# A four-layer graph network: one hidden unit a group moves to ScalarE, root and weights go by pairs of groups, and the product tiles use seven PSUM banks

## Chip, core and metric

One NeuronCore of a Trainium2 chip runs the whole kernel. The metric is the device time of one execution in microseconds, the median of several runs. The engines are called PE (TensorE), DVE (VectorE), ACT (ScalarE), POOL (GpSimd) and SP (SyncE, here it only issues transfers).

## What is computed

Input are 64 graphs of 128 nodes with 128 features and a dense weighted adjacency matrix of 128x128 for each. Four layers follow one another, each with a layer norm, a relu and a residual. Layers 0, 2 and 3 are a handful of 128x128 products per graph. Nearly all time goes to layer 1, which forms a vector for every ordered pair of nodes:

```
hi = x @ W1[:H];  hj = x @ W1[H:]
h  = relu(hi[:, :, None, :] + hj[:, None, :, :] + b1)      # 128 x 128 x 128 per graph
y  = layernorm(h @ W2 + b2) * gamma + beta
out[b, i] = sum over j of adj[b, i, j] * y[b, i, j]
```

## The kernel before, in words

In layer 1 a *unit* is one node j of a graph (one 128x128 tile of h, then one 128x128 tile Z = h @ W2 in PSUM). Eight units are a *group*, 16 groups (`GPG`) a graph, 1024 groups in all. Each group passes through every engine:

- **Hidden tile.** With a = hj + b1 kept negated (`NAT`) and b = hi (`BT`), max(b, -a) is relu(a + b) - a, and the missing a @ W2 comes in through PE. POOL forms seven of the eight tiles of a group (`pool_hidden`, L374), DVE one (`hidden`, L631). They go into `HID`, a ring of four groups, so POOL waits until PE has read the group four before.
- **Product.** PE fills one PSUM bank with four units (a *quad*): one bf16 product of 512 columns (L836) adds a @ W2 + b2, then four fp32 products follow (L842), each of which the trace shows as two instructions. The ring has `BANKS = 8` banks. Before it fills bank number j (counted through, two per group) PE waits in L836 until DVE has summed bank j - 8, by the semaphore `summed`. At the end of a bank it raises `z_ready`.
- **Squares.** ACT squares each Z with a sum along the row (`squares`, L486: an ACTIVATE and an ACTIVATION_READ_ACCUMULATOR each) into `VAR`, and takes one root of eight values per group (`deviation`, L478). The root of group g - 1 is placed between the two quads of group g.
- **Sum.** DVE takes the reciprocal (`inverse`, L636), multiplies with the adjacency (`weights`, L640) and then adds w * Z into `UP` unit by unit (`sums`, L654; L650 for the first four of a graph). At the end of a graph a reduce folds four partial sums into one (`keep_u`, L661).

The order on DVE for group g is: reciprocal of g, the second quad of g - 1, weights of g, hidden tile of g + 4, first quad of g. ACT, POOL, PE and DVE each run an own instruction loop (`Fori`) over 48 groups (`BODY`), 21 turns (`ITERS`) after 16 groups written out. Nothing but semaphores ties them together. SP loads the next graph's copies (`NATS`, `BTS`, `ADJS`, `AROWS`) three graphs deep.

Of the kernel before, what the change touches and what calls it, by code (L numbers as in the profile page):

```python
# [43 lines left out]
BANKS = 8  # L44
GRING = 3
BODY = GRING * GPG
# [7 lines left out]
POOL_UNITS = 7  # L54
DVE_UNITS = UG - POOL_UNITS
# [3 lines left out]
def gnn_stack(nc, x, adj, nodemask, w0, b0, w1, b1, w2, b2, gamma, beta, theta, bias2,  # L59
# [3 lines left out]
    with ExitStack() as ctx:  # L63
# [9 lines left out]
        NAT = sb("NAT", [P, GRAPHS * P])  # L73
        BT = sb("BT", [P, GRAPHS * P])
# [13 lines left out]
        B1 = sb("B1", [P, 1]); NB1 = sb("NB1", [P, 1]); B31 = sb("B31", [P, 1])  # L88
# [3 lines left out]
        GAMR = sb("GAMR", [P, P])  # L92
        DIAGE = sb("DIAGE", [P, P])
# [28 lines left out]
        UP = share(3 * SLOTS * CW, GRING * QUAD * P).rearrange("p (h u l) -> p h u l", h=GRING, u=QUAD)  # L122
        AROWS = sb("AROWS", [P, GRING, QUAD * P], BF16)
        NATS = sb("NATS", [P, GRING, P]); BTS = sb("BTS", [P, GRING, P]); ADJS = sb("ADJS", [P, GRING, P])
        VAR = sb("VAR", [P, RING, UG]); STD = sb("STD", [P, RING, UG])
        RSTD = sb("RSTD", [P, RING, UG]); W = sb("W", [P, RING, UG])

        PS = ctx.enter_context(nc.psum_tensor("PS", [P, 8, 512], F32))

# [33 lines left out]

        def gslot(k):
            return (HEAD + k) // GPG % GRING
# [41 lines left out]
        hid_ready = sem("hid_ready"); pool_hid = sem("pool_hid"); z_ready = sem("z_ready")  # L207
        squared = sem("squared"); std_ready = sem("std_ready"); rstd_ready = sem("rstd_ready")
        weight_ready = sem("weight_ready"); summed = sem("summed"); u_kept = sem("u_kept")
# [22 lines left out]
        def _(sp):  # L232
# [39 lines left out]
            def load_graph(b, h):  # L272
                sp.dma_start(NATS[:, h, :], NAT[:, bass.ds(b * P, P)]).then_inc(staged[h], 16)
                sp.dma_start(BTS[:, h, :], BT[:, bass.ds(b * P, P)]).then_inc(staged[h], 16)
                sp.dma_start(ADJS[:, h, :], adj[bass.ds(b, 1)].rearrange("b n f -> n (b f)")).then_inc(staged[h], 16)
# [3 lines left out]
            for b in range(GRING):  # L279
                load_graph(b, b)  # L280
            sp.wait_ge(a_stored[0], 16 * ROUNDS)
            for b in range(GRING):
                load_rows(b, b)
# [7 lines left out]
            def next_graph(b, h):  # L291
                wait_apart(sp, summed, b * P - (GRING - 1) * P)
                load_graph(b, h)
                load_rows(b, h)

            with sp.Fori(1, GRAPHS // GRING) as t:
                for h in range(GRING):
                    next_graph(t * GRING + h, h)
            for b in range(GRAPHS // GRING * GRING, GRAPHS):
                next_graph(b, b % GRING)  # L300
# [22 lines left out]
        def _(pool):  # L323
# [4 lines left out]
            pool.wait_ge(const_step, 2)  # L328
            nc.gpsimd.affine_select(out=IDENT[:], in_=IDENT[:], compare_op=ALU.not_equal, fill=1.0, base=0,
                                    pattern=[[-1, P]], channel_multiplier=1).then_inc(ident_ready, 1)  # L330
            for t in range(PARTS):
                pool.wait_ge(const_step, 2 + t)
                nc.gpsimd.affine_select(out=SEL[:], in_=SEL[:], compare_op=ALU.not_equal, fill=1.0, base=-QUADS * t,
                                        pattern=[[-1, QUADS]], channel_multiplier=1).then_inc(const_step, 1)
# [34 lines left out]
            def pool_hidden(g, k):  # L369
                if first_unit(k) == 0:  # L370
                    wait_apart(pool, staged[gslot(k)], turn(g, k) * 48 + 48)
                for u in range(DVE_UNITS, UG):
                    i = first_unit(k) + u
                    ins = nc.gpsimd.tensor_scalar(HID[:, slot(k), u, :], BTS[:, gslot(k), :], BIG,  # L374
                                                  NATS[:, gslot(k), i:i + 1], ALU.min, ALU.max)
# [17 lines left out]
            def scale_u(n, c, k):  # L393
# [5 lines left out]
                nc.gpsimd.tensor_tensor(H[c][:], chunk(NAT, n), rows4(GAMR), ALU.mult).then_inc(u_scaled, 1)  # L399
# [15 lines left out]
        def _(act):  # L415
# [11 lines left out]
            act.wait_ge(pool_const, 2)  # L427
# [14 lines left out]
            def keep_na(n, c, k):  # L442
                act.wait_ge(ab_ready, n + 1)
                act.wait_ge(a_stored[c], k * 16 + 16)
                nc.scalar.activation(H[c][:], bank(c, 0), ACT.Identity, bias=NB1[:, 0:1], scale=-1.0)
                nc.scalar.activation(chunk(NAT, n), bank(c, 0), ACT.Identity, bias=NB1[:, 0:1],
                                     scale=-1.0).then_inc(na_kept, 1)
# [27 lines left out]
            def deviation(g, k):  # L475
# [14 lines left out]
            def act_group(it, k):  # L490
                g = group_at(it, k)
                squares(g, k, 0)
                if not (isinstance(g, int) and g == 0):
                    deviation(group_at(it, k - 1), k - 1)
                squares(g, k, 1)

            for k in range(-HEAD, 0):
                act_group(0, k)
            with act.Fori(0, ITERS) as it:
                for k in range(BODY):  # L500
                    act_group(it, k)
            deviation(GROUPS - 1, BODY - 1)
# [30 lines left out]
        def _(dve):  # L533
# [53 lines left out]
            def keep_b(n, c, k):  # L587
                dve.wait_ge(ab_ready, n + 1)
                nc.vector.tensor_copy(chunk(BT, n), bank(c, 1)).then_inc(b_kept, 1)

            def full_a(n, c, k):
                dve.wait_ge(a_prod, n + 1)
                nc.vector.tensor_tensor(AF[c][:], bank(c, 0), rows4(B2C), ALU.add).then_inc(a_full, 1)

            def constants():
# [3 lines left out]
                nc.vector.tensor_scalar(NB1[:], B1[:], -1.0, None, ALU.mult)  # L599
# [27 lines left out]
            def hidden(g, k):  # L627
                if first_unit(k) == 0:
                    wait_apart(dve, staged[gslot(k)], turn(g, k) * 48 + 48)
                i = first_unit(k)  # L630
                nc.vector.tensor_tensor(HID[:, slot(k), 0, :], NATS[:, gslot(k), i:i + 1].broadcast_to([P, P]),  # L631
                                        BTS[:, gslot(k), :], ALU.max).then_inc(hid_ready, 1)

            def inverse(g, k):
                wait_apart(dve, std_ready, g + 1)
                nc.vector.reciprocal(RSTD[:, slot(k)], STD[:, slot(k)]).then_inc(rstd_ready, 1)  # L636

            def weights(g, k):
# [278 lines left out]
```

## Time and profile before

| | us |
|---|---|
| median of 3 runs (3099.52 to 3101.30) | 3100.61 |
| the profiled execution, its own time | 3094.94 |
| its span in the trace | 3092.5 |
| DVE busy | 2880.8 (93%) |
| POOL busy | 2710.4 (88%) |
| PE busy, weight loads beside it | 2671.8 (86%), 2411.8 (78%) |
| ACT busy | 2628.2 (85%) |
| DMA, share of the 16 engines | 5.5% |

The span is what the trace covers of one execution. Busy times overlap between engines, and four engines lie within 10% of one another, so shares do not say which one sets the pace; the order of waits inside one group does.

### The profile page before, as it was taken

Reading aid. Unit: us, or ns where it says so; the run is one execution under the profiler, and the core shown is the slowest. Engines: PE = TensorE matmul, PEld = TensorE weight load, DVE = VectorE, ACT = ScalarE, POOL = GpSimd, SP = SyncE. Lnnn points to the kernel's source line nnn. Section 1 sums busy time; section 2 is a strip of 40 time slices with the busy share of each in tenths; the row PEclk is TensorE's granted clock in tenths of the full one; section 3 lists DMA queues with packets and bytes.
Section 4 is the critical chain, followed back from the end, with each engine's and each line's share of the span. In section 5 each row is a group of like instructions: output and inputs, shape, how many; then the busy total and the mean of one; then the engine's idle time right before and its main releaser. Section 6 shows DMA issues by size and latency. Waiting matters only on the chain.

```text
span 3092.5 us, 92323 instructions
## 1 busy us (share of the span) xinstructions
PE 2671.8 (86%) x19467; PEld 2411.8 (78%) x19809; DVE 2880.8 (93%) x12189; ACT 2628.2 (85%) x17891; POOL 2710.4 (88%) x7276
## 2 busy tenths in 40 slices
PE   5789898898988989889898898988889898898978
PEld 4578787788877878778787787878878887787867
DVE  6879999999999999999999999999999999999988
ACT  6889898898988989889898888989889898898956
POOL 3599998898988989889898998999889998899922
PEclk9999999999999999999999999999999999999989
DMA  3400000000000000000000000000000000000012
GB/s 93 106 20 10 7 10 11 10 8 9 10 10 8 8 11 10 11 7 10 11 10 9 9 10 11 10 7 10 10 11 10 7 10 11 10 7 23 2 30 66
DMA packets 96504, 50.16 MB, mean 16 GB/s; under 512 B 30672, under 2 KB 95824, under 8 KB 95824
## 3 DMA queue, kind: packets, MB, share of 16 engines
q1 hardware_dynamic: 95824, 42.83, 5.0%
q8 instruction: 215, 3.52, 0.5%
q14 instruction: 465, 3.81, 0.4%
HBM read 23.93 MB, written 10.49 MB: 11 GB/s over the span
## 4 chain that ended last, share of the span: by engine, by line
DVE 69%; issue 17%; PE 5%; ACT 3%; POOL 3%; DVEq 1%; DMA 1%; SPq 0%; ACTq 0%; POOLq 0%
DVE ARENA L654 55%; DVE W L640 5%; DVE RSTD L636 4%; PE PS L770 3%; DVE ARENA L631 3%; POOL ARENA L374 2%; DVE ARENA L650 2%; PE PS L842 1%; ACT ARENA L423 1%; ACT ARENA L486 1%; DMA ARENA<-in_adj 1%; DVEq L226 1%; PE PS L877 0%; DVE NAT L661 0%; DVEq L653 0%
## 5 line engine op out<-in xcount | busy, mean ns | idle before, releaser
L374 POOL TENSOR_SCALAR ARENA<-BTS,NATS 128x128 f32<-128x128 f32 x7168 | 2593.8, 380 | 174.8 <-PE PS L842 166.8
L486 ACT ACTIVATE ARENA<-PS 128x128 bf16<-128x128 f32 x8192 | 2172.8, 294 | 358.8 <-PE PS L842 334.5
L842 PE MATMUL PS<-W2C,ARENA 128*128 128x128 f32 x16384 | 2238.4, 280 | 183.1 <-POOL ARENA L374 61.8
L842 PEld LDWEIGHTS PS<-W2C,ARENA 128*128 128x128 f32 x16384 | 2112.0, 194 | 167.1 <-issue 62.1
L654 DVE SCALAR_TENSOR_TENSOR ARENA<-PS,W,ARENA 128x128 f32<-128x128 f32 x7936 | 2177.9, 336 | 0.1
L486 ACT ACTIVATION_READ_ACCUMULATOR ARENA<-PS 128x1 f32 x8192 | 1830.3, 225 | 0.0
L836 PE MATMUL PS<-AROWS,SEL 128*128 128x512 bf16 x1706 | 662.8, 388 | 147.1 <-DVE ARENA L654 65.1
L836 PEld LDWEIGHTS PS<-AROWS,SEL 128*128 128x128 bf16 x2048 | 198.6, 97 | 378.3 <-DVE ARENA L654 304.1
L478 ACT ACTIVATE STD<-VAR,EPSC 128x8 f32<-128x8 f32 x1024 | 326.7, 319 | 0.0
L636 DVE RECIPROCAL RSTD<-STD 128x8 f32<-128x8 f32 x1024 | 196.2, 192 | 135.3 <-ACT STD L478 106.1
L631 DVE TENSOR_TENSOR ARENA<-NATS,BTS 128x128 f32<-128x128 f32 x1024 | 309.2, 302 | 0.0
L640 DVE TENSOR_TENSOR W<-RSTD,ADJS 128x8 f32<-128x8 f32 x1024 | 236.1, 231 | 0.0
L423 ACT ACTIVATE ARENA<-X,NM,RS 128x128 f32 (+1 forms) x192 | 78.8, 485 | 14.7 <-DVE NM L551 14.7
L403 POOL TENSOR_TENSOR X<-X,BIAS2R 128x512 f32 (+1 forms) x16 | 20.3, 1271 | 78.8 <-ACT ARENA L423 78.8
L650 DVE TENSOR_SCALAR ARENA<-PS,W 128x128 f32<-128x128 f32 x256 | 71.1, 335 | 0.0
L661 DVE TENSOR_REDUCE NAT<-ARENA 128x512 f32 (+1 forms) x64 | 66.8, 1043 | 0.2 <-DVE ARENA L654 0.2
L536 DVE BATCH_NORM_STATS2 ST<-X 128x6 f32 (+1 forms) x256 | 55.0, 276 | 8.0 <-DMA ARENA<-in_adj 4.7
L770 PE MATMUL PS<-ADJT,ARENA 128*128 (+1 forms) x256 | 46.9, 300 | 12.4 <-ACT ARENA L423 12.4
L770 PEld LDWEIGHTS PS<-ADJT,ARENA 128*128 128x128 f32 x256 | 40.2, 213 | 21.9 <-issue 21.9
L345 POOL TENSOR_TENSOR ARENA<-ARENA 128x512 bf16<-128x512 f32 x16 | 18.5, 1155 | 34.0 <-ACT ARENA L455 34.0
L783 PE MATMUL PS<-IDENT,ARENA 128*128 128x128 f32 x64 | 12.6, 329 | 35.4 <-DMA ARENA<-in_adj 24.4
L341 POOL TENSOR_TENSOR ARENA<-ARENA 128x512 f32<-128x512 f32 x16 | 18.6, 1160 | 26.3 <-ACT ARENA L451 26.3
(80 smaller groups left out, 780.8 us busy)
## 6 DMA issues: line engine op xcount, KB each, us to landing
ARENA<-in_adj SPq DMA_DIRECT2D x32, 256.0 KB, 3.7
a_scratch<-ARENA SPq DMA_DIRECT2D x16, 384.0 KB, 3.5
AROWS<-a_scratch SPq DMA_DIRECT2D x64, 96.0 KB, 2.0
X<-in_x SPq DMA_DIRECT2D x16, 256.0 KB, 3.7
NATS<-NAT SPq DMA_DIRECT2D x64, 64.0 KB, 1.8
BTS<-BT SPq DMA_DIRECT2D x64, 64.0 KB, 1.9
ADJS<-in_adj SPq DMA_DIRECT2D x64, 64.0 KB, 1.9
out_x<-X SPq DMA_DIRECT2D x16, 256.0 KB, 2.3
```

The lines of the kernel that those rows point to most:

```text
L374: ins = nc.gpsimd.tensor_scalar(HID[:, slot(k), u, :], BTS[:, gslot(k), :], BIG, NATS[:, gslot(k), i:i + 1], ALU.min, ALU.max)
L423: ins = nc.scalar.activation(H[c][:, b, :], X[:, bass.ds(n * CW + b * P, P)], ACT.Relu, bias=nm[c][:, b:b + 1], scale=rs[c][:, b:b + 1])
L478: nc.scalar.activation(STD[:, s], VAR[:, s], ACT.Sqrt, bias=EPSC[:, 0:1], scale=1.0 / P).then_inc(std_ready, 1)
L486: ins = nc.scalar.activation(JUNK[:, b, u, :], PS[:, b, u * P:u * P + P], ACT.Square, accum_out=VAR[:, slot(k), i:i + 1])
L631: nc.vector.tensor_tensor(HID[:, slot(k), 0, :], NATS[:, gslot(k), i:i + 1].broadcast_to([P, P]), BTS[:, gslot(k), :], ALU.max).then_inc(h ...
L636: nc.vector.reciprocal(RSTD[:, slot(k)], STD[:, slot(k)]).then_inc(rstd_ready, 1)
L640: nc.vector.tensor_tensor(W[:, slot(k)], RSTD[:, slot(k)], ADJS[:, gslot(k), first_unit(k):first_unit(k) + UG], ALU.mult).then_inc(weight_ ...
L650: ins = nc.vector.tensor_scalar(UP[:, h, u, :], z, W[:, slot(k), i:i + 1], None, ALU.mult)
L654: ins = nc.vector.scalar_tensor_tensor(out=UP[:, h, u, :], in0=z, scalar=W[:, slot(k), i:i + 1], in1=UP[:, h, u, :], op0=ALU.mult, op1=ALU ...
L770: ins = nc.tensor.matmul(dst[:, b, :], l(b), m(b), start=(k == 0), stop=(k == len(pairs) - 1))
L836: nc.tensor.matmul(PS[:, b, :], SEL[:, quad:quad + 1].broadcast_to([P, P]), AROWS[:, h, :], start=True, stop=False, skip_group_check=True)
L842: ins = nc.tensor.matmul(PS[:, b, u * P:u * P + P], HID[:, slot(k), q * QUAD + u, :], W2C[:], start=False, stop=(u == QUAD - 1), skip_grou ...
```

## The change

The changed kernel computes the same. ACT now forms the hidden tile of unit 0 of every group (`act_hidden`, an ACTIVATE Relu with a per-partition bias), DVE forms unit 1 of every second group only, and POOL the rest: seven tiles of an even group, six of an odd one. The formula is turned round for this (`PB` holds a, `NA` holds -b, min(a, -b) enters with the negated weights). ACT takes one root of 16 values per pair of groups, DVE one reciprocal and one multiplication of 16 values per pair. The sums of squares (`VAR`) live in the eighth PSUM bank, and the Z tiles have a ring of seven. The reduce at the end of a graph becomes two additions (`fold`, `keep_u`). The loops span 112 groups (seven graphs) instead of 48, so `ITERS` is 9 instead of 21, since bank numbers now repeat after seven.

```diff
-BANKS = 8
-GRING = 3
-BODY = GRING * GPG
+BANKS = 7
+TURN = 7
+GSLOT = (0, 1, 2, 3, 0, 1, 2)
+GRING = 4
+BODY = TURN * GPG
...
+        VAR = PS[:, BANKS, 0:RING * UG].rearrange("p (r u) -> p r u", r=RING)
...
             def pool_hidden(g, k):
...
-                for u in range(DVE_UNITS, UG):
+                for u in range(DVE_UNIT + on_dve(k), UG):
...
+            def act_hidden(g, k):
+                if first_unit(k) == 0:
+                    act.wait_ge(staged[gslot(k)], loads(g, k) * 48)
+                j = first_unit(k) + ACT_UNIT
+                nc.scalar.activation(HID[:, slot(k), ACT_UNIT, :], NAS[:, gslot(k), :], ACT.Relu,
+                                     bias=PBS[:, gslot(k), j:j + 1], scale=-1.0).then_inc(act_hid, 1)
+
+            def deviation(m, k):
                 s = slot(k)
-                act.wait_ge(squared, 2 * g + 2)
-                nc.scalar.activation(STD[:, s], VAR[:, s], ACT.Sqrt, bias=EPSC[:, 0:1],
-                                     scale=1.0 / P).then_inc(std_ready, 1)
+                act.wait_ge(squared, 4 * m + 4)
+                nc.scalar.activation(STD[:, pslot(k)], VAR[:, s:s + 2, :].rearrange("p g u -> p (g u)"), ACT.Sqrt,
+                                     bias=EPSC[:, 0:1], scale=1.0 / P).then_inc(std_ready, 1)
...
                 squares(g, k, 0)
-                if not (isinstance(g, int) and g == 0):
-                    deviation(group_at(it, k - 1), k - 1)
                 squares(g, k, 1)
+                if k + RING < BODY or not isinstance(it, int) or it < ITERS - 1:
+                    act_hidden(group_at(it, k + RING), k + RING)
+                if k % 2 == 1:
+                    deviation(it * (BODY // 2) + (HEAD + k) // 2, k - 1)
...
+            def fold(g, k):
+                wait_apart(dve, summed, g * UG + UG)
+                nc.vector.tensor_tensor(FOLD[:], UP[:, uslot(k), 0:2, :], UP[:, uslot(k), 2:4, :],
+                                        ALU.add).then_inc(folded, 1)
...
-            def group(it, k):
+            def pair(it, k):
                 g = group_at(it, k)
+                m = it * (BODY // 2) + (HEAD + k) // 2
                 later = not (isinstance(g, int) and g == 0)
                 before = group_at(it, k - 1)
-                inverse(g, k)
+                inverse(m, k)
                 if later:
                     sums(before, k - 1, 1)
-                weights(g, k)
-                if k + RING < BODY or not isinstance(it, int) or it < ITERS - 1:
-                    hidden(group_at(it, k + RING), k + RING)
+                weights(m, k)
+                if k + 1 + RING < BODY or not isinstance(it, int) or it < ITERS - 1:
+                    hidden(group_at(it, k + 1 + RING), k + 1 + RING)
+                if later and first_unit(k) == 0:
+                    fold(before, k - 1)
+                dve.wait_ge(weight_ready, m + 1)
+                sums(g, k, 0)
                 if later and first_unit(k) == 0:
                     keep_u(before, k - 1)
-                dve.wait_ge(weight_ready, g + 1)
-                sums(g, k, 0)
+                sums(g, k, 1)
+                sums(group_at(it, k + 1), k + 1, 0)
...
                     if not (isinstance(g, int) and 2 * g + q < BANKS):
                         pe.wait_ge(summed, g * UG + (q + 1 - BANKS) * QUAD)
```

On DVE, inside a graph, the program before has this sequence for one group (STD, RSTD and W are root, reciprocal and weights; ARENA holds the partial sums and hidden tiles):

```order
L636 RECIPROCAL RSTD<-STD 128x8 [waits std_ready]
L654 SCALAR_TENSOR_TENSOR ARENA<-PS,W,ARENA 128x128 [waits summed]
...
L640 TENSOR_TENSOR W<-RSTD,ADJS 128x8 [waits rstd_ready]
L631 TENSOR_TENSOR ARENA<-NATS,BTS 128x128
L654 SCALAR_TENSOR_TENSOR ARENA<-PS,W,ARENA 128x128 [waits summed,weight_ready]
...
L636 RECIPROCAL RSTD<-STD 128x8 [waits std_ready]
```

Each of the two L654 rows is the first of four units of a quad; the other three are left out. The changed program has this at the same place, for a pair of groups (of each quad its first unit):

```order
L682 RECIPROCAL RSTD<-STD 128x16 [waits std_ready]
L701 SCALAR_TENSOR_TENSOR ARENA<-PS,W,ARENA 128x128 [waits summed]
...
L686 TENSOR_TENSOR W<-RSTD,ADJS 128x16 [waits rstd_ready]
L677 TENSOR_TENSOR ARENA<-PBS,NAS 128x128 [waits staged1]
L701 SCALAR_TENSOR_TENSOR ARENA<-PS,W,ARENA 128x128 [waits summed,weight_ready]
...
L682 RECIPROCAL RSTD<-STD 128x16 [waits std_ready]
```

One quad stands between reciprocal and weights as before, but three quads instead of one follow the weights ahead of the next reciprocal (twelve units, of which the row with weight_ready is the first).

On ACT the program before runs, for one group:

```order
L486 ACTIVATE ARENA,VAR<-PS 128x128 [waits z_ready]
L486 ACTIVATE ARENA,VAR<-PS 128x128 x3
L478 ACTIVATE STD<-VAR,EPSC 128x8 [waits squared]
L486 ACTIVATE ARENA,VAR<-PS 128x128 [waits z_ready]
L486 ACTIVATE ARENA,VAR<-PS 128x128 x3
```

The changed program runs at the end of a pair of groups:

```order
L526 ACTIVATE ARENA,PS<-PS 128x128 [waits z_ready]
L526 ACTIVATE ARENA,PS<-PS 128x128 x3
L512 ACTIVATE ARENA<-NAS,PBS 128x128
L518 ACTIVATE STD<-PS,EPSC 128x16 [waits squared]
L526 ACTIVATE ARENA,PS<-PS 128x128 [waits z_ready]
```

The root of a pair now stands directly behind the squares of that pair's own last quad, with the relu tile (L512) of a later group between them. Before, a quad of the next group lay between a group's last square and its root.

## Rows read from the trace of the kernel before

**Rows 1.** Groups of instructions on the page: busy us, mean ns | idle before, releaser.
```profile
L374 POOL TENSOR_SCALAR ARENA<-BTS,NATS 128x128 f32<-128x128 f32 x7168 | 2593.8, 380 | 174.8 <-PE PS L842 166.8
L654 DVE SCALAR_TENSOR_TENSOR ARENA<-PS,W,ARENA 128x128 f32<-128x128 f32 x7936 | 2177.9, 336 | 0.1
L631 DVE TENSOR_TENSOR ARENA<-NATS,BTS 128x128 f32<-128x128 f32 x1024 | 309.2, 302 | 0.0
```

**Rows 2.** Timeline of POOL: start us, duration us, what, count [idle before].
```profile
526.24 40.79 POOL L374 TENSOR_SCALAR ARENA<-BTS,NATS 128x128 f32<-128x128 f32 x112 [0.52 <-PE PS L842]
567.55 30.37 POOL L374 TENSOR_SCALAR ARENA<-BTS,NATS 128x128 f32<-128x128 f32 x84 [0.52 <-PE PS L842]
605.17 10.21 POOL L374 TENSOR_SCALAR ARENA<-BTS,NATS 128x128 f32<-128x128 f32 x28 [7.25 <-PE PS L842]
...
2824.02 90.70 POOL L374 TENSOR_SCALAR ARENA<-BTS,NATS 128x128 f32<-128x128 f32 x252 [6.87 <-PE PS L842]
```

**Rows 3.** Timeline of all engines within one group of the steady stretch.
```profile
1499.86 0.19 DVE L636 RECIPROCAL RSTD<-STD 128x8 f32<-128x8 f32 x1
...
1500.96 0.25 DVE L640 TENSOR_TENSOR W<-RSTD,ADJS 128x8 f32<-128x8 f32 x1
...
1501.36 1.11 DVE L654 SCALAR_TENSOR_TENSOR ARENA<-PS,W,ARENA 128x128 f32<-128x128 f32 x4
1501.37 0.28 ACT L486 ACTIVATE ARENA<-PS 128x128 bf16<-128x128 f32 x1 [0.16 <-PE PS L842]
...
1502.39 0.32 ACT L478 ACTIVATE STD<-VAR,EPSC 128x8 f32<-128x8 f32 x1
1502.39 0.18 DVE L636 RECIPROCAL RSTD<-STD 128x8 f32<-128x8 f32 x1
...
1502.52 0.10 PEld L836 LDWEIGHTS PS<-AROWS,SEL 128*128 128x128 bf16 x1 [0.28 <-DVE ARENA L654]
```

**Rows 4.** Timeline around one turn of the loops, where DVE waited for a root.
```profile
1120.80 0.39 PE L836 MATMUL PS<-AROWS,SEL 128*128 128x512 bf16 x1 [2.73 <-DVE ARENA L654]
...
1124.01 1.87 PE L842 MATMUL PS<-W2C,ARENA 128*128 128x128 f32 x8 [2.83 <-issue]
...
1126.94 0.32 ACT L478 ACTIVATE STD<-VAR,EPSC 128x8 f32<-128x8 f32 x1
...
1127.40 0.20 DVE L636 RECIPROCAL RSTD<-STD 128x8 f32<-128x8 f32 x1 [4.34 <-ACT STD L478]
...
1128.55 0.18 DVE L640 TENSOR_TENSOR W<-RSTD,ADJS 128x8 f32<-128x8 f32 x1
...
1128.86 1.12 DVE L654 SCALAR_TENSOR_TENSOR ARENA<-PS,W,ARENA 128x128 f32<-128x128 f32 x4
```

**Rows 5.** Timeline after the reduce at a graph's end, where PE waited for a bank.
```profile
1005.08 0.10 PEld L836 LDWEIGHTS PS<-AROWS,SEL 128*128 128x128 bf16 x1 [1.37 <-DVE ARENA L650]
...
1005.31 1.10 PE L842 MATMUL PS<-W2C,ARENA 128*128 128x128 f32 x8
...
1006.45 0.28 ACT L486 ACTIVATE ARENA<-PS 128x128 bf16<-128x128 f32 x1 [1.26 <-PE PS L842]
```

**Rows 6.** Groups of ACT outside layer 1: busy us, mean ns | idle before.
```profile
L423 ACT ACTIVATE ARENA<-X,NM,RS 128x128 f32 (+1 forms) x192 | 78.8, 485 | 14.7 <-DVE NM L551 14.7
...
L440 ACT ACTIVATE ARENA<-PS 128x512 f32<-128x512 f32 x16 | 9.5, 596 | 2.0 <-PE PS L799 1.5
...
L446 ACT ACTIVATE NAT<-PS,NB 128x512 f32<-128x512 f32 x4 | 2.7, 676 | 0.0
...
L451 ACT ACTIVATE ARENA<-ARENA 128x512 bf16<-128x512 f32 x16 | 10.0, 625 | 2.4 <-DVE ARENA L593 2.4
```

**Rows 7.** A DVE addition of 512 columns outside layer 1 (same columns).
```profile
L742 DVE TENSOR_TENSOR X<-ARENA,X 128x512 f32 (+1 forms) x16 | 10.9, 683 | 0.1
```

**Rows 8.** Windows: length, busy of PE, PEld, DVE, ACT, POOL, then PE clock, DMA.
```profile
30.00:60.00 30.00, 22.49 (x128) 15.99 (x126) 25.33 (x89) 25.36 (x59) 13.14 (x12) 1.00 0.24 62
...
1124.00:1127.00 3.00, 2.99 (x15) 2.83 (x15) 0.00 (x0) 1.08 (x9) 0.00 (x0) 0.55 0.02 5
```

More of the change, by code:

```diff
@@ L43 @@
 RING = 4
-BANKS = 8
-GRING = 3
-BODY = GRING * GPG
+BANKS = 7
+TURN = 7
+GSLOT = (0, 1, 2, 3, 0, 1, 2)
+GRING = 4
+USES = tuple(GSLOT.count(s) for s in range(GRING))
+USLOT = (0, 1, 0, 1, 0, 1, 2)
+URING = 3
+BODY = TURN * GPG
 HEAD = GPG
@@ L162, in bank_at, with pslot, on_dve, graph_in_turn @@
             return (2 * (HEAD + k) + q) % BANKS
-        def gslot(k):
-            return (HEAD + k) // GPG % GRING
+        def pslot(k):
+            return (HEAD + k) // 2 % 2
+        def on_dve(k):
+            return (HEAD + k) % 2 == 1
+        def graph_in_turn(k):
+            return (HEAD + k) // GPG % TURN
+        def gslot(k):
+            return GSLOT[graph_in_turn(k)]
+        def uslot(k):
+            return USLOT[graph_in_turn(k)]
+        def loads(g, k):
+            r = graph_in_turn(k)
+            return turn(g, k) * USES[GSLOT[r]] + (GSLOT[:r].count(GSLOT[r]) + 1)
         def first_unit(k):
@@ L291, in next_graph @@
             def next_graph(b, h):
-                wait_apart(sp, summed, b * P - (GRING - 1) * P)
+                wait_apart(sp, summed, b * P - (SLOTS - 2) * P)
                 load_graph(b, h)
                 load_rows(b, h)
[L296 to L300, printed above, removed]
+            for b in range(SLOTS - 1, TURN):
+                next_graph(b, GSLOT[b])
+            with sp.Fori(1, GRAPHS // TURN) as t:
+                for r in range(TURN):
+                    next_graph(t * TURN + r, GSLOT[r])
+            for b in range(GRAPHS // TURN * TURN, GRAPHS):
+                next_graph(b, GSLOT[b % TURN])
             def reload(n, c):
@@ L444, in keep_na @@
                 act.wait_ge(a_stored[c], k * 16 + 16)
-                nc.scalar.activation(H[c][:], bank(c, 0), ACT.Identity, bias=NB1[:, 0:1], scale=-1.0)
-                nc.scalar.activation(chunk(NAT, n), bank(c, 0), ACT.Identity, bias=NB1[:, 0:1],
-                                     scale=-1.0).then_inc(na_kept, 1)
+                nc.scalar.activation(H[c][:], bank(c, 0), ACT.Identity, bias=B1[:, 0:1])
+                nc.scalar.activation(chunk(PB, n), bank(c, 0), ACT.Identity, bias=B1[:, 0:1]).then_inc(na_kept, 1)
             def part0(n, c, k):
@@ L686, in _ @@
             with dve.Fori(0, ITERS - 1) as it:
-                for k in range(BODY):
-                    group(it, k)
-            for k in range(BODY):
-                group(ITERS - 1, k)
+                for k in range(0, BODY, 2):
+                    pair(it, k)
+            for k in range(0, BODY, 2):
+                pair(ITERS - 1, k)
             sums(GROUPS - 1, BODY - 1, 1)
+            fold(GROUPS - 1, BODY - 1)
             keep_u(GROUPS - 1, BODY - 1)
@@ L809, in a_times_w2 @@
                 pe.wait_ge(na_kept, n + 1)
-                four(bank(c, 0), lambda b: H[c][:, b, :], lambda b: NW2C[:]).then_inc(a_prod, 1)
+                four(bank(c, 0), lambda b: H[c][:, b, :], lambda b: W2C[:]).then_inc(a_prod, 1)
             def step1(r, q):
```

129 lines of the change are left out of this document (72 added, 57 removed).

## The prediction, made before the changed kernel ran

> **What bounds the kernel now.** I read the groups of the page first, then POOL's timeline over all of layer 1, then the timeline of all engines inside one group. The groups show two engines with next to no idle time: DVE's sums stand with 0.1 us of idle before 7936 instructions, and POOL has 174.8 us in all [rows 1]. POOL's timeline shows where that is. A graph of 16 groups takes 567.55 - 526.24 = 41.31 us, of which POOL works 40.79 for 112 tiles and waits 0.52 [rows 2]. Then, once in 48 groups, it waits 7.25 us. Such long waits stand 20 times; from 605.17 to 2824.02 are 17 turns, 130.52 us each [rows 2], so a turn is 3 x 41.33 us and 6.5 us on top.
>
> DVE needs the same 41.3. One group goes from reciprocal to reciprocal in 1502.39 - 1499.86 = 2.53 us, without a gap [rows 3]: 1.10 from reciprocal to weights (one quad between), 0.40 for weights and hidden tile, 1.03 for the other quad. Sixteen of them are 40.4, and the reduce at a graph's end is the rest of 41.3. PE waits for a bank (0.28 us before its weight load) and ACT for PE (0.16) [rows 3]. So DVE and POOL set the pace together, and the 6.5 us come from the loops. At a turn PE begins its next bank 2.73 us late, then again waits 2.83 us for "issue", that is for nothing but its own instructions, and the next eight products take 1.87 us [rows 4] where 1.10 is usual [rows 5]; everybody else then waits for PE.
>
> **What each engine has to do afterwards.** Per pair of groups DVE keeps 16 units and drops one reciprocal, one weights and one hidden tile: 1.10 + 0.40 + 3 x 1.03 = 4.6 us against 2 x 2.53. The two additions in place of the reduce I take at 0.6 us a graph together: 128 columns are 302 ns [rows 1], 512 are 683 [rows 7], so a fold of 256 adds (683 - 302)/3 = 0.13 to the 0.22 that a hidden tile takes between its neighbours, 0.35, and the second addition is 0.22. DVE alone: 8 x 4.6 + 0.6 = 37.4 a graph. POOL has 104 tiles instead of 112, 104/112 x 40.79 + 0.5 = 38.4. ACT keeps its quad at 1.02 us (start of squares to start of the root, 1501.37 to 1502.39 [rows 3]) and gains a relu.
>
> That relu's cost is not in the trace. 192 relus of 128x128 from SBUF, four in a row each time, with scale and bias both read per partition, keep ACT busy 78.8 us, 1.64 for four; one lasts 0.485 [rows 6], so they start (1.64 - 0.485)/3 = 0.385 apart: the upper end. The new one has a bias only. An ACTIVATE with a bias from a tile and 512 columns takes 676 ns, one without 596, so a pointer is 80; from SBUF 512 columns take 625 [rows 6], less some 310 for 384 columns is 315, plus the pointer 395, and 0.1 of that overlaps the next, as in L423. I take 0.30; the lower end is the row without any pointer, 0.315 less 0.1, so 0.22. With it ACT needs 16 x (2 x 1.01 + 0.30) + 8 x 0.2 = 38.7 a graph. Without any wait the graph would take 38.7 or so. The Trainium skill (VectorE: DVE Perf Modes, the errata section) gives ScalarE 224 cycles plus one per column from SBUF, which at 128 columns is an estimate of 293 ns. The row with two pointers gives 385; by the page the sum below would be 4 us less (512 x 0.007), by that row 44 us more (512 x 0.085).
>
> **The wait that comes in.** The root of a pair needs all four banks of the pair squared. Number the banks through: pair m has 4m to 4m+3. DVE's reciprocal of pair m+1 waits for bank 4m+7. With seven banks PE may fill 4m+7 only when DVE has summed 4m, and 4m is the *second* quad that DVE sums after the reciprocal of pair m. The other two quads of DVE (4m+1, 4m+2) are all the cover that this loop has. Going round it once:
>
> - Reciprocal of m to the end of quad 4m on DVE: in the rows where DVE waited for its root, 1127.40 to 1128.86 + 1.12 = 1129.98: 2.58 [rows 4].
> - To PE's weight load for the freed bank: 1502.52 - (1501.36 + 1.11) = 0.05 [rows 3].
> - Weight load to ACT's first square, both having waited: 1006.45 - 1005.08 = 1.37 [rows 5].
> - Squares of the quad to the next ACT instruction: 1.02 [rows 3].
> - The relu placed before the root: 0.30.
> - Root to reciprocal: 1127.40 - 1126.94 = 0.46 [rows 4].
>
> Sum 5.78 us a pair, more than the 4.6 that DVE works and the 5.06 that two groups take now. DVE stands idle 1.2 us in each pair with quad 4m-1 ready, because the reciprocal stands ahead of it in the queue, and all that follows on DVE waits behind it: the sums that free PE's banks. In the first pair of a graph the fold stands between weights and quad 4m, on the path, 0.35; the second addition comes after 4m and lies in DVE's idle time, else 0.2 x 64 = 14 us. A graph is 8 x 5.78 + 0.35 = 46.6, against 41.33: +5.26, times 64 = +337 us.
>
> Inside this loop ACT has time: bank 4m+6 is ready 1.4 us after DVE finished 4m-1, near 2.6 us after the reciprocal, and its squares end at 3.6, ahead of 4m+7 at 4.0. POOL gets 4.7 us of work per pair of 5.78, PE 4 x 1.1. Cheaper hidden tiles on POOL and DVE therefore buy nothing; their saving becomes idle time.
>
> **The loops.** 112 groups in place of 48: 8 jumps back instead of 20. At 6.5 us each that is -78. The jumps still hit PE first, and PE has about 1.3 us of idle per pair to set against them, but ACT's and POOL's loops grow too; if those lost as much again, not overlapped, it would be 8 x 6.5 = 52 us more. If a jump cost 10 us I should have -50. Setup (one pass over 16 chunks, same count of instructions), the four copies of a graph (loaded with the same lead of one graph) and the program's two ends I take as unchanged: what differs there is the operand of an operation on 16 chunks, 0.1 us on each at most, 2 us if nothing hid it.
>
> **Accumulators in PSUM.** No row has ACT write to PSUM. The squares' read-out and the root could be somewhat quicker: an ACTIVATE of 512 columns takes 596 ns from PSUM and 625 from SBUF [rows 6], so 0.03 to 0.04 for each of root and read-out, 0.08 a pair or -40 us; as much to the other side if the write costs more. I take nothing. Sixteen values instead of eight cost under 0.02 for each of three instructions.
>
> **The sum**: span 3092.5 + 337 - 78 = 3351, own time 3094.9 + 259 = 3354. The median of the runs stands 0.2% over that own time, so 3100.6 + 259 = 3360. The mechanism's own bounds: a pair from 5.62 (both PSUM gains and a relu of 0.22) to 5.95 (relu at 0.385, wider operands, a slower write), each 0.1 being 51 us: 3278 to 3447, and with the dearer jumps below a little more.
>
> **Rivals.**
> - *The loop of waits does not close, faster.* If a pair's round trip were under DVE's and ACT's own work, the graph would take ACT's 38.7 to POOL's 38.4: 64 x (38.7 - 41.33) - 78 = -246, 2855 us. For it speaks that every engine gets less to do. Against it stand five measured legs and an estimated one, which together would have to lose 0.9 us; even no change needs (41.33 + 1.22 - 0.35)/8 = 5.27, 0.5 less than the sum. The place to look is whether the root really waits for a bank freed only after quad 4m; the code's counts say so. 0.08, with results between the two included (0.03 for no change).
> - *PE's clock falls in the new gaps.* PE would be busy 4.4 of 5.78 us, 76%. In the stretch 1124 to 1127, after 6 us with two instructions, the granted clock was 0.55 and eight products took 1.87 [rows 8, 4]; that on every bank adds 0.8 for the products and 0.25 for the wide one, +1.0 a pair, 3360 + 540 = 3900. Against it: in 30:60 PE was busy 75% at a clock of 1.00 [rows 8], and after the 1.37 us gap eight products took 1.10 [rows 5]; the new gaps are 0.3 and 1.0 us. 0.04. The Trainium skill (TensorE: Matmul & The Clock Gate, on what is happening) sets the clock by how busy PE has recently been; the trace agrees with its 0.55 after the long stop.
> - *The jumps do not get fewer in cost.* Longer loops stall on three engines, not one: 8 x 13 = 104 instead of 52, result 3360 + 52 = 3412. Inside the range; 0.1.
>
> **Chances.** The new loop of waits, in any size that ends above the time before: 0.75 with the plain jumps, 0.1 with dearer ones, 0.04 with the low clock: 0.89 slower. 0.03 within 0.2% (6 us, what a measurement of this kernel can tell), 0.08 faster. The range leaves out the faster cases (0.08), no change (0.03), the low clock (0.04) and about 0.05 of the mechanism's own tails: 3265 to 3450.
>
> **What the next profile shows if this is right.** Before DVE's reciprocal (L682) an idle time of 1.1 to 1.2 us released by ACT's root, 512 times, some 550 us in all. Reciprocal to reciprocal 5.8 us. POOL's timeline in pieces of about 46.6 us a graph with waits in every group and only 8 long ones. ACT's relu starting 0.3 before its neighbour, and the root right behind. PE's weight load for L894 waiting for DVE twice a pair. The clock near 1.0 outside the turns. I am wrong if DVE stays without idle time, if the reciprocal is released by something else (a hidden tile late, a staged copy), or if the relu lasts much longer than 0.4 us.

## The result, and the profile after

The changed kernel takes 3335.8 us (median of 4, 3335.4 to 3339.2) against 3100.95 for the kernel before on the same chip: ratio 1.0759, 95% interval 1.074 to 1.0777. It is 7.6% slower. Forecast were 3360 us and a range of 3265 to 3450.

The head of the page of the changed kernel, its largest groups (busy us, mean ns | idle before, releaser), in the order of the page:

```profile
span 3334.3 us, 91064 instructions
...
PE 2769.3 (83%) x19809; PEld 2370.5 (71%) x19809; DVE 2687.2 (81%) x10717; ACT 2753.3 (83%) x18403; POOL 2513.6 (75%) x6766
...
L405 POOL TENSOR_SCALAR ARENA<-NAS,PBS 128x128 f32<-128x128 f32 x6656 | 2396.2, 380 | 609.2 <-PE PS L902 544.3
L526 ACT ACTIVATE ARENA<-PS 128x128 bf16<-128x128 f32 x8192 | 2148.4, 341 | 472.0 <-PE PS L902 459.2
L701 DVE SCALAR_TENSOR_TENSOR ARENA<-PS,W,ARENA 128x128 f32<-128x128 f32 x7936 | 2112.8, 338 | 2.8 <-issue 2.4
...
L682 DVE RECIPROCAL RSTD<-STD 128x16 f32<-128x16 f32 x512 | 129.5, 253 | 566.1 <-ACT STD L518 566.1
```

DVE and POOL did get less to do: 2687 us in place of 2881, and 2514 in place of 2710. What they gained is idle time. POOL waits 609 us before its tiles instead of 175 [rows 1], and DVE, whose sums still have nearly no idle time of their own, stands 566 us before the reciprocal, all of it until ACT's root, 512 times. That is the row to look for: the engine that had no gap now has one, at a single place. ACT is the exception in what the change saves: it got the relus and is busy 2753 us in place of 2628.

POOL's timeline (start us, duration us, what, count [idle before]) shows the new pace:

```profile
945.47 4.76 POOL L405 TENSOR_SCALAR ARENA<-NAS,PBS 128x128 f32<-128x128 f32 x13 [0.66 <-PE PS L902]
951.23 4.76 POOL L405 TENSOR_SCALAR ARENA<-NAS,PBS 128x128 f32<-128x128 f32 x13 [1.00 <-PE PS L902]
956.99 4.76 POOL L405 TENSOR_SCALAR ARENA<-NAS,PBS 128x128 f32<-128x128 f32 x13 [1.00 <-PE PS L902]
...
968.42 4.76 POOL L405 TENSOR_SCALAR ARENA<-NAS,PBS 128x128 f32<-128x128 f32 x13 [0.66 <-PE PS L902]
...
991.69 4.76 POOL L405 TENSOR_SCALAR ARENA<-NAS,PBS 128x128 f32<-128x128 f32 x13 [0.66 <-PE PS L902]
```

Thirteen tiles are a pair of groups. They begin 5.76 us apart and POOL works 4.76 of them; eight pairs, one graph, lie between 945.47 and 991.69, that is 46.2 us a graph where there were 41.31 [rows 2]. POOL waits once in a pair, not in every group as the prediction had it.

One round of the loop of waits, from the timeline of all engines of the changed kernel (between these rows stand others of the same stretch):

```profile
1126.73 0.25 DVE L682 RECIPROCAL RSTD<-STD 128x16 f32<-128x16 f32 x1 [0.71 <-ACT STD L518]
...
1127.88 0.19 DVE L686 TENSOR_TENSOR W<-RSTD,ADJS 128x16 f32<-128x16 f32 x1
...
1128.21 3.19 DVE L701 SCALAR_TENSOR_TENSOR ARENA<-PS,W,ARENA 128x128 f32<-128x128 f32 x12
...
1129.39 0.10 PEld L894 LDWEIGHTS PS<-AROWS,SEL 128*128 128x128 bf16 x1
...
1130.71 0.28 ACT L526 ACTIVATE ARENA<-PS 128x128 bf16<-128x128 f32 x1
...
1131.67 0.43 ACT L512 ACTIVATE ARENA<-NAS,PBS 128x128 f32<-128x128 f32 x1
1131.96 0.30 ACT L518 ACTIVATE STD<-PS,EPSC 128x16 f32<-128x16 f32 x1
...
1132.41 0.25 DVE L682 RECIPROCAL RSTD<-STD 128x16 f32<-128x16 f32 x1 [1.00 <-ACT STD L518]
```

Read down: reciprocal 1126.73; one quad, then weights at 1127.88; the next quad begins at 1128.21, and when it ends PE loads for the freed bank (1129.39); ACT's squares of that bank begin at 1130.71; relu 1131.67; root 1131.96; reciprocal 1132.41. DVE finished its twelve units at 1131.40 and had nothing to do for 1.00 us.

PE's clock stayed up: the granted clock is 0.99 in the steady stretch, where PE is busy 84% of the time (window: length, busy of PE, PEld, DVE, ACT, POOL, clock, DMA):

```profile
1000.00:2000.00 1000.00, 841.31 (x6089) 723.56 (x6090) 814.10 (x3258) 840.86 (x5924) 789.80 (x2201) 0.99 0.03 8
```

### The profile page after: what moved, and what is told of

Read it like the earlier page. It is cut to its first block, busy times and chain, and to the rows that moved or that the text cites. A ratio compares the mean times of both kernels' runs of the same rounds, so it can differ in the third digit from the quotient of the medians.

```text
span 3334.3 us, 91064 instructions
## 1 busy us (share of the span) xinstructions
PE 2769.3 (83%) x19809; PEld 2370.5 (71%) x19809; DVE 2687.2 (81%) x10717; ACT 2753.3 (83%) x18403; POOL 2513.6 (75%) x6766
## 4 chain that ended last, share of the span: by engine, by line
PE 43%; ACT 24%; DVE 20%; issue 10%; DVEq 1%; DMA 1%; POOL 0%; SPq 0%; ACTq 0%; POOLq 0%
PE PS L902 28%; ACT ARENA L526 16%; DVE ARENA L701 15%; PE PS L894 11%; ACT STD L518 5%; PE PS L828 3%; ACT ARENA L512 2%; DVE ARENA L697 2%; DVE RSTD L682 1%; ACT ARENA L454 1%; DVEq L700 1%; DMA ARENA<-in_adj 0%; PE PS L938 0%; DVE ARENA L677 0%; DVEq L252 0%
## 5 line engine op out<-in xcount | busy, mean ns | idle before, releaser
L405 POOL TENSOR_SCALAR ARENA<-NAS,PBS 128x128 f32<-128x128 f32 x6656 | 2396.2, 380 | 609.2 <-PE PS L902 544.3
L902 PE MATMUL PS<-NW2C,ARENA 128*128 128x128 f32 x14336 | 1949.0, 276 | 0.0
L902 PEld LDWEIGHTS PS<-NW2C,ARENA 128*128 128x128 f32 x14336 | 1866.8, 194 | 33.5
L526 ACT ACTIVATION_READ_ACCUMULATOR ARENA<-PS 128x1 f32 x8192 | 1697.8, 209 | 0.0
L894 PE MATMUL PS<-AROWS,SEL 128*128 128x512 bf16 x2048 | 792.5, 387 | 450.9 <-DVE ARENA L701 418.1
L682 DVE RECIPROCAL RSTD<-STD 128x16 f32<-128x16 f32 x512 | 129.5, 253 | 566.1 <-ACT STD L518 566.1
L512 ACT ACTIVATE ARENA<-NAS,PBS 128x128 f32<-128x128 f32 x1024 | 473.9, 463 | 0.0
L902 PE MATMUL PS<-W2C,ARENA 128*128 128x128 f32 x2048 | 437.9, 296 | 25.5 <-issue 20.1
L902 PEld LDWEIGHTS PS<-W2C,ARENA 128*128 128x128 f32 x2048 | 322.9, 190 | 150.3 <-issue 83.6
L518 ACT ACTIVATE STD<-PS,EPSC 128x16 f32<-128x16 f32 x512 | 154.1, 301 | 0.1
L677 DVE TENSOR_TENSOR ARENA<-PBS,NAS 128x128 f32<-128x128 f32 x512 | 145.9, 285 | 0.0
```

The costliest lines, as they stand in the source:

```text
L405: ins = nc.gpsimd.tensor_scalar(HID[:, slot(k), u, :], NAS[:, gslot(k), :], PBS[:, gslot(k), j:j + 1], -BIG, ALU.min, ALU.max)
L512: nc.scalar.activation(HID[:, slot(k), ACT_UNIT, :], NAS[:, gslot(k), :], ACT.Relu, bias=PBS[:, gslot(k), j:j + 1], scale=-1.0).then_inc(a ...
L518: nc.scalar.activation(STD[:, pslot(k)], VAR[:, s:s + 2, :].rearrange("p g u -> p (g u)"), ACT.Sqrt, bias=EPSC[:, 0:1], scale=1.0 / P).the ...
L526: ins = nc.scalar.activation(JUNK[:, b, u, :], PS[:, b, u * P:u * P + P], ACT.Square, accum_out=VAR[:, slot(k), i:i + 1])
L677: nc.vector.tensor_tensor(HID[:, slot(k), DVE_UNIT, :], PBS[:, gslot(k), j:j + 1].broadcast_to([P, P]), NAS[:, gslot(k), :], ALU.min).then ...
L682: nc.vector.reciprocal(RSTD[:, pslot(k)], STD[:, pslot(k)]).then_inc(rstd_ready, 1)
```

## The experiments

The theory: the pair's root closes a loop of waits through the ring of seven banks (5.76 us a pair), longer than any engine's own work. Rivals: ACT is overloaded by its relu and wide roots; seven banks starve PE by themselves. Times of the table stand against the kernel before on the same chip; ratios carry a 95% interval.

| run | median us | ratio to before |
|---|---|---|
| the change | 3335.8 | 1.0759 (1.074 to 1.0777) |
| eight banks | 2902.9 | 0.936 (0.9339 to 0.938) |
| quad first | 2938.9 | 0.9464 (0.9438 to 0.949) |
| root first | 3237.2 | 1.0436 (1.0413 to 1.046) |
| six banks | 3962.6, one run | - |
| seven banks, root per group | 2944.7 | 0.9507 (0.949 to 0.9524) |
| seven banks, sums of squares in SBUF | 3348.1 | 1.0809 (1.0789 to 1.0828) |
| before, loops of 144 groups | 3002.0 | 0.9693 (0.9671 to 0.9714) |
| eight banks, late root, two jumps | 2879.6 | 0.9299 (0.9283 to 0.9316) |
| the same, split quad | 2955.3 | 0.9539 (0.952 to 0.9557) |
| eight banks, two jumps | 2848.2 | 0.9204 (0.9183 to 0.9225) |

**Eight banks.** All of the change but the ring of seven and its PSUM accumulators. These are two edits at once; a later run changes the accumulators alone.

```diff
-BANKS = 7
+BANKS = 8
-        VAR = PS[:, BANKS, 0:RING * UG].rearrange("p (r u) -> p r u", r=RING)
+        VAR = sb("VAR", [P, RING, UG])
```

> The changed kernel with the ring of eight banks back and the sums of squares in SBUF; all else as changed. Theory of the loop of waits: bank 4m+7 then waits for quad 4m-1, the first that DVE sums after the reciprocal, so weights, hidden tile and one quad (1.4 us) leave the loop, 5.76 becomes 4.3 us a pair, which is under the work of DVE (4.6) and POOL (38.4 a graph). Time near 3336 - 64 x (46.3 - 38.6) = 2843 us; idle before the reciprocal under 100 us. Rival, ACT is simply overloaded by relu and wide roots, or PE by more waits for hidden tiles: no change from 3336, within 20 us.

2902.9 us, 13% under the change. ACT, with the same relus and roots, was no obstacle to that, so the first rival falls. The reciprocal's idle time:

```profile
L682 DVE RECIPROCAL RSTD<-STD 128x16 f32<-128x16 f32 x512 | 128.1, 250 | 141.6 <-ACT STD L518 129.0
```

It is 60 us slower than I expected, and the idle time is 142 us where I had under 100. A pair takes 4.90 us and a graph 39.24. Now ACT is the limit; its timeline at the end of a pair:

```profile
1503.15 0.53 ACT L526 ACTIVATE ARENA<-PS 128x128 bf16<-128x128 f32 x1
1503.30 0.46 ACT L526 ACTIVATION_READ_ACCUMULATOR ARENA<-PS 128x1 f32 x1
1503.40 0.66 ACT L512 ACTIVATE ARENA<-NAS,PBS 128x128 f32<-128x128 f32 x1
1503.80 0.45 ACT L518 ACTIVATE STD<-VAR,EPSC 128x16 f32<-128x16 f32 x1
1504.01 0.40 ACT L526 ACTIVATE ARENA<-PS 128x128 bf16<-128x128 f32 x1
```

No idle time stands in these rows, but from relu to root pass 0.40 and not 0.29: the root starts right behind the end of the last read-out (1503.30 + 0.46 = 1503.76), whose values it needs. Where the root stands later, in the run with the late root, the relu is followed by the next square after 0.29. 16 x 0.25 + 0.29 + 0.40 + 0.21 = 4.90. The place of the root, right behind its own squares, costs 0.11 even where the loop does not bind.

**Quad first.** Seven banks; DVE sums the last quad of the pair before ahead of the reciprocal.

```diff
-                inverse(m, k)
                 if later:
                     sums(before, k - 1, 1)
+                inverse(m, k)
                 weights(m, k)
```

> The changed kernel with seven banks, but DVE sums quad 4m-1 ahead of the pair's reciprocal instead of behind it. Theory of the loop: that quad (1.03 us) leaves the loop, the latency from reciprocal to weights (about 0.2) enters it: 5.76 becomes 4.9 a pair, a graph 39.5, time 3336 - 64 x 6.8 = 2901 us. Rival, the number of banks alone bounds PE whatever DVE's order is: no change, 3336. Rival, overloaded ACT: no change.

2938.9 us with seven banks. Both rivals said 3336; the order of two lines on DVE takes 12% off. DVE's timeline shows that it is the limit now:

```profile
1500.71 0.25 DVE L682 RECIPROCAL RSTD<-STD 128x16 f32<-128x16 f32 x1
1501.00 0.29 DVE L686 TENSOR_TENSOR W<-RSTD,ADJS 128x16 f32<-128x16 f32 x1
1501.21 0.28 DVE L677 TENSOR_TENSOR ARENA<-PBS,NAS 128x128 f32<-128x128 f32 x1
1501.43 4.23 DVE L701 SCALAR_TENSOR_TENSOR ARENA<-PS,W,ARENA 128x128 f32<-128x128 f32 x16
1505.63 0.25 DVE L682 RECIPROCAL RSTD<-STD 128x16 f32<-128x16 f32 x1
```

4.92 a pair, of which 0.29 is the latency from reciprocal to weights that a quad used to cover. Of the 38 us over my figure, 26 are in the graph, which takes 39.9 and not 39.5; its first pair, with the fold, takes 5.49.

**Root first.** ACT takes the root ahead of the relu.

```diff
-                if k + RING < BODY or not isinstance(it, int) or it < ITERS - 1:
-                    act_hidden(group_at(it, k + RING), k + RING)
                 if k % 2 == 1:
                     deviation(it * (BODY // 2) + (HEAD + k) // 2, k - 1)
+                if k + RING < BODY or not isinstance(it, int) or it < ITERS - 1:
+                    act_hidden(group_at(it, k + RING), k + RING)
```

> The changed kernel with ACT's root placed ahead of the relu at the end of a pair. Theory of the loop: the relu's 0.29 us leave it, and the root must now wait for the last read-out of the squares, 0.1 to 0.2: a pair 5.6 to 5.65, time 3336 - 512 x 0.13 = 3270 us (3250 to 3290). Rival, ACT's whole work sets the pace: no change, as the work is the same.

3237.2 us, 33 under my figure and below the range of 3250 to 3290: a pair takes 5.52 instead of 5.76, where I had 5.6 to 5.65. ACT's work is the same, only its order in the loop changed. Three pieces, medians over some 300 pairs of both traces: first square to root 1.14 instead of 1.25; root to reciprocal 0.42 instead of 0.45; and on DVE reciprocal to the end of quad 4m 2.59 instead of 2.69. The last I did not expect: it lies between weights and hidden tile (0.08 instead of 0.19 between their starts), neither of which was touched. The traces tie it to POOL: in the changed kernel the distance is 0.19 in 301 pairs, whose weights start about 0.13 us after the start of a POOL tile, and 0.08 in 71 pairs, where it is about 0.25 us; with six banks, where POOL stands idle at that moment, it is 0.08 in 472 of 507 pairs. No run moved POOL's tiles alone, so this is a correlation and not a cause shown.

**Six banks.** PE's wait asks for one quad more.

```diff
-                    if not (isinstance(g, int) and 2 * g + q < BANKS):
-                        pe.wait_ge(summed, g * UG + (q + 1 - BANKS) * QUAD)
+                    if not (isinstance(g, int) and 2 * g + q < BANKS - 1):
+                        pe.wait_ge(summed, g * UG + (q + 2 - BANKS) * QUAD)
```

> The changed kernel, where PE waits as if there were six banks (each wait asks for one quad more). Theory of the loop: 4m+7 waits for quad 4m+1, one quad of 1.03 us more in the loop: 6.79 a pair, a graph 54.6, time 3336 + 64 x 8.2 = 3863 us. Rival, overloaded ACT: PE has idle time to spare, so at most 100 us more.

3962.6 us in one run. A pair takes 6.90 (expected 6.79), which is 56 of the 100 us over the figure. 35 pairs of 8.3 to 9 us add about 59 more, and each of them holds a stretch at the lower clock; small terms the other way make up the difference. First the wait of an ordinary pair and its window, then one of the long pairs, in PE's rows and in windows of 2 us:

```profile
1304.48 0.10 PEld L894 LDWEIGHTS PS<-AROWS,SEL 128*128 128x128 bf16 x1 [2.11 <-DVE ARENA L701]
...
1311.38 0.10 PEld L894 LDWEIGHTS PS<-AROWS,SEL 128*128 128x128 bf16 x1 [2.11 <-DVE ARENA L701]
...
1313.89 1.49 PE L902 MATMUL PS<-NW2C,ARENA 128*128 128x128 f32 x6
...
1315.59 1.57 PE L902 MATMUL PS<-NW2C,ARENA 128*128 128x128 f32 x8
```

```profile
1304.00:1311.00 7.00, 4.91 (x36) 4.27 (x36) 4.75 (x21) 5.09 (x36) 4.52 (x13) 1.00 0.02 5
...
1310.00:1312.00 2.00, 0.62 (x5) 0.60 (x6) 1.91 (x9) 0.94 (x8) 0.65 (x2) 1.00 0.00 0
1312.00:1314.00 2.00, 1.62 (x10) 1.27 (x10) 2.00 (x9) 1.30 (x9) 1.13 (x3) 0.81 0.24 70
1314.00:1316.00 2.00, 2.00 (x10) 1.85 (x10) 1.25 (x5) 0.68 (x6) 1.48 (x5) 0.50 0.27 78
1316.00:1318.00 2.00, 2.00 (x16) 1.96 (x15) 0.00 (x0) 1.31 (x12) 0.63 (x2) 0.83 0.00 0
```

PE had waited 2.11 us, and a little later its granted clock was 0.50, the lower of the two levels (1.2 GHz), so six products took 1.49 us instead of 0.83. But PE waits 2.11 us once in every pair of this run, and in most pairs, as in the one at 1304.48, the clock stays 1.00. So the wait alone does not decide it; why these pairs and not the others is not shown. The clock rival of the prediction is real, but it came one bank further on and not in the changed kernel, where the longest usual gap is about 1 us, the clock 0.99, and the low level stands in layer 1 only at its two ends and at the eight jumps.

**Seven banks, root per group.** The change with root, reciprocal and weights per group again (`deviation` waits for 2g + 2 and stands between the quads of the next group, `pair` becomes the former order):

```diff
                 squares(g, k, 0)
+                if not (isinstance(g, int) and g == 0):
+                    deviation(group_at(it, k - 1), k - 1)
                 squares(g, k, 1)
...
-                if k % 2 == 1:
-                    deviation(it * (BODY // 2) + (HEAD + k) // 2, k - 1)
...
-                sums(g, k, 1)
-                sums(group_at(it, k + 1), k + 1, 0)
```

> The changed kernel with seven banks, PSUM accumulators, ACT's relu and the long loops, but root, reciprocal and weights per group again, in the order of the kernel before (the root of g between the two quads of g + 1 on ACT). Theory: the loss is in the pair's loop of waits, not in the seven banks as such, since a group's root waits for a bank freed three groups earlier. DVE then works about 2.42 a group and ACT 8 x 0.2425 + 0.29 + 0.19 = 2.42: a graph 39.3, time 3336 - 64 x 7 = 2888 us. Rival, a ring of seven starves PE by itself: above 3200 us. A second rival, ACT overloaded by its relu: 3336.

2944.7 us, so seven banks by themselves do not starve PE: DVE's idle time before the reciprocal is 73 us in all, 64 of them until ACT's root. It is the pair on seven banks that fails. A group takes 2.47 where I had 2.42, hence 57 us over the figure; with that DVE is close to full (93% busy).

**Seven banks, sums of squares in SBUF.** The change with `VAR` in SBUF, bank eight empty.

```diff
-        VAR = PS[:, BANKS, 0:RING * UG].rearrange("p (r u) -> p r u", r=RING)
+        VAR = sb("VAR", [P, RING, UG])
```

> The changed kernel with the sums of squares in SBUF again and bank eight left empty. Estimate from the traces: squares start 0.2425 apart with PSUM accumulators and 0.2505 with SBUF ones, 0.03 for four in the loop, and up to 0.05 on root and read-out: 5.80 to 5.84 a pair, 3355 to 3378 us. If the accumulators' place did not matter to the loop: 3336.

3348.1 us, between my two figures: 12 us over the change by the medians, 0.5% by the ratios (1.0809 and 1.0759, whose intervals just do not meet; measured on two chips). The trace has the expected loss on ACT, first square to relu 1.014 instead of 0.962 and root to reciprocal 0.462 instead of 0.445, but DVE's leg is 2.616 instead of 2.688 and the pair takes 5.76 in both; a graph takes 46.4 instead of 46.3. The accumulators' place is worth 0.4 to 0.5% here.

**Before, with loops of 144 groups.** Nothing of the change but fewer jumps (`turn` then counts in 48 groups).

```diff
-BODY = GRING * GPG
+TURNG = GRING * GPG
+BODY = 9 * GPG
```

> The kernel before with one edit: its loops span 144 groups instead of 48, so 6 jumps back instead of 20. If a jump costs what its trace shows (6.4 us more for the graph that holds one): 3101 - 14 x 6.4 = 3011 us. If the longer loops of ACT, DVE and POOL add stalls of their own: 3030 to 3060. If the jumps had been covered: 3101.

3002.0 us: 94 us for 14 jumps, 6.7 each. This part of the change's arithmetic holds, and nothing shows of a further cost of longer loops on the other engines.

**Eight banks, late root, two jumps.** The root of a pair moves behind the first quad of the next pair on ACT, DVE has the quad first, and the loops span 336 groups (`TURN = 21`, rings of three).

```diff
                 squares(g, k, 0)
+                if k % 2 == 0 and not (isinstance(g, int) and g == 0):
+                    deviation(it * (BODY // 2) + ((HEAD + k) // 2 - 1), k - 2)
                 squares(g, k, 1)
```

> Eight banks with sums of squares in SBUF, root per pair but placed after the first quad of the next pair on ACT (its wait for the last read-out is then covered), quad 4m-1 ahead of the reciprocal on DVE, and loops over 336 groups (2 jumps). In the run with eight banks ACT had no gap: 4.90 a pair, of which 0.40 from relu to root. Here ACT needs 16 x 0.25 + 2 x 0.29 + 0.19 = 4.78, DVE and POOL 4.75 to 4.8: a graph 38.6 to 38.8, against 39.24, and 6 jumps of 7 us less: 2903 - 35 - 42 = 2826 us. If the later root closes the loop of waits again (bank 4m-1 freed to next reciprocal about 4.2 by the legs, plus a quad if they are off): up to 2950.

2879.6 us, 54 over the figure. A pair takes 4.91, no better than with eight banks alone: ACT was relieved, but DVE has the same pitch as in the run with the quad first, with the same 0.29 open between reciprocal and weights.

**The same, split quad.** The reciprocal stands between the second and third unit of the quad.

```diff
                 if later:
-                    sums(before, k - 1, 1)
+                    sums(before, k - 1, 1, range(2))
                 inverse(m, k)
+                if later:
+                    sums(before, k - 1, 1, range(2, QUAD))
                 weights(m, k)
```

> As the run with eight banks and the late root, but the reciprocal stands between the second and third unit of quad 4m-1 on DVE, so its latency to the weights is covered by two sums. In that run DVE had a pitch of 4.91 a pair, as in the run with seven banks and quad 4m-1 first (4.92), of which 0.29 lay between reciprocal and weights. If DVE's latency was the bound there: back to 4.6 to 4.7 on DVE, and ACT's 4.78 sets the pace, a graph 38.7, time 2880 - 64 x 1.0 = 2816 us. If ACT was the bound there: no change, 2880. If two units more close the loop of waits: above 2900.

2955.3 us, slower, the third branch of the expectation. DVE waits for the root again, in 450 pairs. One pair, from its reciprocal to the next:

```profile
1509.15 0.25 DVE L683 RECIPROCAL RSTD<-STD 128x16 f32<-128x16 f32 x1
...
1511.43 0.10 PEld L897 LDWEIGHTS PS<-AROWS,SEL 128*128 128x128 bf16 x1 [0.41 <-DVE ARENA L702]
...
1512.79 0.28 ACT L526 ACTIVATE ARENA<-PS 128x128 bf16<-128x128 f32 x1
...
1513.81 0.32 ACT L518 ACTIVATE STD<-VAR,EPSC 128x16 f32<-128x16 f32 x1
...
1514.27 0.25 DVE L683 RECIPROCAL RSTD<-STD 128x16 f32<-128x16 f32 x1 [0.31 <-ACT STD L518]
```

The loop closes through another bank than before. The late root of pair m+1 stands behind the squares of bank 4m+8, and with eight banks PE may fill 4m+8 only when DVE has summed quad 4m, as in the changed kernel. The medians: reciprocal to the end of quad 4m 2.14, to PE's weight load 0.05 (the row at 1511.43), to ACT's first square of 4m+8 1.37, its four squares 1.01, root to reciprocal 0.47. That makes 5.04, and the pair takes 5.04. With the whole quad 4m-1 ahead of the reciprocal the first leg was 1.86, and the sum is 4.76 with the others alike, under DVE's 4.91. A late root and two units more are enough to close the loop again, on eight banks. The expectations had looked for it at bank 4m-1.

**Eight banks, two jumps.** The first experiment with the long loops only.

```diff
-TURN = 7
-GSLOT = (0, 1, 2, 3, 0, 1, 2)
-GRING = 4
+TURN = 21
+GSLOT = (0, 1, 2) * 7
+GRING = 3
-USLOT = (0, 1, 0, 1, 0, 1, 2)
+USLOT = (0, 1, 2) * 7
```

> The run with eight banks and sums of squares in SBUF (2903 us), with its loops over 336 groups instead of 112: 2 jumps instead of 8, nothing else. By the 7 us of a jump in its trace: 2903 - 42 = 2861 us, a graph unchanged at 39.2. If what the late root gained in the run before was only the jumps, this is equal or faster than that run's 2880. If longer programs stall elsewhere: 2880 to 2900.

2848.2 us (expected 2861), ratio 0.9204 (0.9183 to 0.9225): the fastest, 8% under the kernel before and 31 us under the run with the late root and the quad first. These two together cost time on eight banks (a graph takes 39.7 with them, 39.2 without); what that run had over the plain one were the jumps. Which of the two costs it, no run tells apart.

## Why the prediction held, step by step

- **Who sets the pace.** Forecast was that a loop of waits takes over from DVE and POOL, with 1.1 to 1.2 us idle before each reciprocal, some 550 us in all. Measured: 566.1 us before 512 reciprocals, released by ACT's root. An ordinary pair has 1.01 us of it, a little less than forecast; the rest of the sum, some 50 us, stands at the jumps. The interventions show the cause: breaking the loop by a bank, by DVE's order or by roots per group each takes 391 to 433 us off; lengthening it by one quad (six banks) adds 627, some 59 of them in the pairs with the low clock.
- **The legs**, medians of the changed kernel's trace over some 300 pairs, forecast in brackets: reciprocal to the end of quad 4m 2.69 (2.58); to PE's weight load 0.05 (0.05); to ACT's first square 1.32 (1.37); squares 0.96 (1.02); relu 0.29 (0.30); root to reciprocal 0.445 (0.46). Sum 5.76 (5.78). Two errors cancel: DVE's leg was 0.11 short, ACT's and PE's 0.13 long.
- **The relu.** 0.292 us from its start to the root, against 0.30; the row with two pointers, 0.385 [rows 6], was the upper bound and is far off. The Trainium skill (VectorE: DVE Perf Modes, the errata section) gives ScalarE 224 cycles plus one per column from SBUF, an estimate of 293 ns for 128 columns. The trace agrees with that.
- **A graph.** 46.3 us against 46.6: the fold costs 0.31 on the path (first pair 6.07, others 5.76) instead of 0.35, and two pairs of a graph take 5.68. That is -19 us, where the forecast was 24 too high. The seven graphs that are written out behind the loops took about 45.2 each, another 7 us less that no term had; small terms the other way, the jumps among them, make up the difference.
- **The jumps.** 8 left, 6.9 us each (a graph of 53.2 instead of 46.3) against 6.5 forecast; and 6.7 each in the run that changed nothing else. The step was -78 and came out at about -75. That PE is what stops fits the eighth of them: there PE alone jumps back, while the other engines have their last turn written out, and the graph takes 53.3 like the rest.
- **Accumulators.** Taken at nothing, between -40 and +40; putting them back in SBUF cost 12 us by the medians, 0.5% by the ratios.
- **What was mis-sized.** The floor without waits, 38.7 us a graph from ACT, which the faster rival was priced with: eight banks gave 39.2, since the root waits for its last read-out on ACT (0.40 from relu to root). The runs with eight banks, the quad first, the root per group and the late root came out 38 to 60 us above what I had expected of them. In the prediction this touches only the rival's 2855 us. PE's share was also too low: 76% was forecast and 84% measured; nothing in the sum hung on it. And "every engine gets less to do", said for the faster rival, is not so for ACT.
- **The rivals.** The loop did close; the clock stayed at 0.99 (and fell in the six-bank run). The Trainium skill (TensorE: Matmul & The Clock Gate, on what is happening) ties the clock to how busy PE has recently been. The trace of six banks fits that in part: its 0.50 stands behind waits of 2.11 us, but most pairs with the same wait keep 1.00. Dearer jumps did not come: 6.9 us each.

## What to carry to other kernels

When a result is taken once for a larger batch, follow one buffer round: who frees it, who fills it, and which wait of the freeing engine hangs on it. The batch and the ring count together. A root per pair was harmless with eight banks, seven banks were harmless with a root per group, and both together cost 7.6% while DVE and POOL had less to do. Price that loop in legs from the rows before the busy times are compared. Then look at the order in the queue: work that is ready must not stand behind the wait, which here was worth nearly as much as the eighth bank (397 us against 433).

## What the runs showed of the hardware

- A jump back of the instruction loops makes the graph that holds it some 6 to 7.5 us longer, whatever the loop's length: 6.2 and 6.0 us in the kernel before with 48 and with 144 groups, 6.9 in the change with 112, 7.3 in the fastest run with 336. It is PE that stops, twice (2.73 and 2.83 us [rows 4]), and then runs some products at the lower clock (0.55 in 1124 to 1127 [rows 8]).
- ACT's rows grow when it never waits: a square's ACTIVATE is recorded with 0.28 us after a pause and with up to 0.53 in a row without gaps, while the starts stay 0.25 apart. A mean duration is then no cost; the distance of the starts is.
- With the sum's target in PSUM, squares start 0.225, 0.242 and 0.248 apart in a quad, and 0.266, 0.249 and 0.249 with it in SBUF (medians, root per pair on seven banks).
- A root that reads the sums of squares starts only when the last read-out has ended: 0.40 us after the relu in between with eight banks, where a square that needs none of them follows the relu after 0.29.
